# Weight loads on ScalarE's queue, early transposes on TensorE, and a new order of the work in a cross-attention and expert kernel

### Which function is being tuned?

```python
# x (8, 112, 256), ctx (8, 375, 256), float32 throughout
def xattn(q, kv, Wq, Wkv, Wc):            # 16 heads of 16
    qp = q @ Wq.T
    scores = qp @ kv.T                     # (8, 112, 375)
    idx = argmax(scores, axis=-1)
    mem = kv[idx]                          # best context row of each token
    mk, mv = split(mem @ Wkv.T, 2)         # one key and one value head, shared by all heads
    logits = heads(qp) @ mk.T * 0.25       # (8, 16, 112, 112)
    return (softmax(logits) @ mv).merged() @ Wc.T

def ffn(x, gate_w, wg, wu, wd, swg, swu, swd):   # 8 experts of 352, top 2, shared of 704
    w = top2_weights(softmax(x @ gate_w.T))
    y = sum_e(w[:, e] * ((silu(x @ wg[e]) * (x @ wu[e])) @ wd[e]))
    return y + (silu(x @ swg) * (x @ swu)) @ swd

x = x + xattn(layernorm(x), ctx, Wq, Wkv, Wc)
x = x + ffn(layernorm(x), ...)
```

### What was edited?

The loads of Wq, Wkv, the gate's weights and Wc are issued by ScalarE at its start. TensorE transposes the identity matrix ten times as soon as it is made, then Wq when it has landed, then the identity five times more, then half of the first context, and then the first normalised rows. The results of the identity's transposes are not used. GpSimd makes its constants ahead of the third part's deviations, and VectorE takes the third part's statistics behind the second part's normalisation; its best row of sequence 0 comes ahead of the third part's normalisation. The order of the steps of all four engines is changed throughout the attention, the shared feed-forward and the splitting of the weights. The operations of the later phases are the same.

```diff
@@ sync
             load_x(0)
             load_x(1)
-            sp.dma_start(wq_sb[:, :, :], Wq.rearrange("(c p) d -> p c d", p=P)).then_inc(wq_landed, 16)
             load_ctx(0)
             load_x(2)
-            sp.dma_start(wkv_sb[:, :], Wkv[:, :]).then_inc(attn_w_landed, 16)
-            sp.dma_start(gw_sb[:, :], gate_w[:, :]).then_inc(attn_w_landed, 16)
-            sp.dma_start(wc_sb[:, :, :], Wc.rearrange("(c p) d -> p c d", p=P)).then_inc(attn_w_landed, 16)
             for b in range(1, 4):
                 load_ctx(b)
@@ gpsimd
-            for b0, b1 in PARTS:
+            def deviations(part):
+                b0, b1 = PARTS[part]
                 pool.wait_ge(ln1_stats, b1)
                 inv_deviation(ln_mv[:, b0:b1, 1], ln_rstd[:, b0:b1]).then_inc(ln1_rstd, 1)
...
+            def constants():
...
+            deviations(0)
+            deviations(1)
+            constants()
+            deviations(2)
             gather_best(0)
@@ tensor
+            def warm_up(n):
+
+                for _ in range(n):
+                    transpose(bank(A0, P, P), ident[:, :])
+
             pe.wait_ge(consts_ready, 1)
+            warm_up(10)
             pe.wait_ge(wq_landed, 16)
+            transpose_square(M0, wq_sb)
+            warm_up(5)
+            ctx_transpose(0, 1)
             tokens_transpose(0)
-            transpose_square(M0, wq_sb)
+            ctx_transpose(0, 0)
+            pe.wait_ge(kvT_sb[1], 1)
+            transpose_small()
+            queries(0, 0)
+            queries(0, 1)
             tokens_transpose(1)
-            ctx_transpose(0, 0)
-            queries(0, 0)
-            ctx_transpose(0, 1)
-            queries(0, 1)
+            scores(0)
             queries(1, 0)
-            scores(0)
-            queries(1, 1)
-            transpose_small()
-            pe.wait_ge(q_sb, 4)
-            tokens_transpose(2)
+            transpose_square(M1, wc_sb)
             pe.wait_ge(w_T, 3)
             ctx_transpose(1, 1)
             pe.wait_ge(best_at_ready, 1)
             ctx_transpose(1, 0)
-            transpose_square(M1, wc_sb)
+            queries(1, 1)
             pe.wait_ge(kvT_sb[1], 2)
             ctx_transpose(2, 1)
             scores(1)
-            queries(2, 0)
-            best_transpose(0)
+            pe.wait_ge(q_sb, 4)
+            tokens_transpose(2)
             pe.wait_ge(kvT_sb[1], 3)
             ctx_transpose(3, 1)
+            best_transpose(0)
             pe.wait_ge(best_at_ready, 2)
             ctx_transpose(2, 0)
+            queries(2, 0)
...
@@ scalar
+            act.dma_start(wq_sb[:, :, :], Wq.rearrange("(c p) d -> p c d", p=P)).then_inc(wq_landed, 16)
+            act.dma_start(wkv_sb[:, :], Wkv[:, :]).then_inc(attn_w_landed, 16)
+            act.dma_start(gw_sb[:, :], gate_w[:, :]).then_inc(attn_w_landed, 16)
+            act.dma_start(wc_sb[:, :, :], Wc.rearrange("(c p) d -> p c d", p=P)).then_inc(attn_w_landed, 16)
...
@@ vector
-            for b in range(B // 2):
-                stats1(b)
+
+            def stats_of(part):
+                for b in range(*PARTS[part]):
+                    stats1(b)
...
-            norm1(0)
-            norm1(1)
-            for b in range(B // 2, B):
-                stats1(b)
...
+            stats_of(0)
+            stats_of(1)
+            norm1(0)
+            mask_heads()
+            norm1(1)
+            stats_of(2)
             best_row(0)
+            norm1(2)
             best_row(1)
```

More of the change, by code:

```diff
@@ L429, in _ @@
[L429 to L434, removed]
@@ L444, in _ @@
-            link(nc.gpsimd.memset(before_e[:, :, :], 1.0))
-            nc.gpsimd.affine_select(out=before_e[:, :, :], in_=before_e[:, :, :], compare_op=ALU.is_gt, fill=0.0, base=0,
-                                    pattern=[[1, E], [-1, E]], channel_multiplier=0).then_inc(consts_ready, 1)
+            def constants():
+                nc.gpsimd.iota(iota_p[:, :], [[1, P]], base=0, channel_multiplier=0,
+                               allow_small_or_imprecise_dtypes=True).then_inc(consts_ready, 1)
+                nc.gpsimd.iota(iota_tile[:, :], [[1, TILES]], base=0, channel_multiplier=0,
+                               allow_small_or_imprecise_dtypes=True).then_inc(consts_ready, 1)
+                nc.gpsimd.iota(iota_e[:, :], [[1, E]], base=0, channel_multiplier=0,
+                               allow_small_or_imprecise_dtypes=True).then_inc(consts_ready, 1)
+                nc.gpsimd.iota(row_limit[:, :], [[P, 7]], base=0, channel_multiplier=0,
+                               allow_small_or_imprecise_dtypes=True).then_inc(consts_ready, 1)
+                nc.gpsimd.iota(row_code[:, 0, :, :], [[1, K], [0, B]], base=0, channel_multiplier=K,
+                               allow_small_or_imprecise_dtypes=True)
+                nc.gpsimd.iota(row_code[:, 1, :, :], [[0, K], [1, B]], base=-NO_SEQ, channel_multiplier=0,
+                               allow_small_or_imprecise_dtypes=True).then_inc(consts_ready, 1)
+                nc.gpsimd.memset(ones_t[:, :], 1.0).then_inc(consts_ready, 1)
+                link(nc.gpsimd.memset(earlier_t[:, :], 1.0))
+                nc.gpsimd.affine_select(out=earlier_t[:, :], in_=earlier_t[:, :], compare_op=ALU.is_gt, fill=0.0, base=0,
+                                        pattern=[[1, L]], channel_multiplier=-1).then_inc(consts_ready, 1)
+                link(nc.gpsimd.memset(before_e[:, :, :], 1.0))
+                nc.gpsimd.affine_select(out=before_e[:, :, :], in_=before_e[:, :, :], compare_op=ALU.is_gt, fill=0.0, base=0,
+                                        pattern=[[1, E], [-1, E]], channel_multiplier=0).then_inc(consts_ready, 1)
@@ L817, in _ @@
             logits(1, 1)
+            scores(4)
             attend(0, 1)
             keys_values(2)
-            scores(4)
             probs_transpose(1, 0)
+            pe.wait_ge(kvT_sb[1], 6)
+            ctx_transpose(6, 1)
             pe.wait_ge(kv_sb, 3)
@@ L826, in _ @@
             logits(2, 0)
-            attend(1, 0)
+            heads_transpose(0)
             pe.wait_ge(best_at_ready, 5)
             ctx_transpose(5, 0)
-            heads_transpose(0)
             pe.wait_ge(probsT_sb[1], 2)
             logits(2, 1)
-            attend(1, 1)
             pe.wait_ge(headsT_sb, 1)
             best_transpose(3)
-            pe.wait_ge(kvT_sb[1], 6)
+            scores(5)
+            attend(1, 1)
+            attend(1, 0)
+            probs_transpose(2, 0)
+            keys_values(3)
+            pe.wait_ge(kvT_sb[1], 7)
             project(0)
-            keys_values(3)
-            scores(5)
             probs_transpose(2, 1)
-            probs_transpose(2, 0)
             pe.wait_ge(kv_sb, 4)
@@ L845, in _ @@
             ctx_transpose(6, 0)
-            pe.wait_ge(probsT_sb[1], 3)
-            logits(3, 1)
-            heads_transpose(1)
             pe.wait_ge(probsT_sb[0], 3)
             logits(3, 0)
+            heads_transpose(1)
+            attend(2, 0)
+            attend(2, 1)
             pe.wait_ge(headsT_sb, 2)
             normed_transpose(0)
-            attend(2, 1)
-            attend(2, 0)
+            logits(3, 1)
             pe.wait_ge(hnT_sb, 1)
             best_transpose(4)
+            scores(6)
+            keys_values(4)
+            probs_transpose(3, 0)
             pe.wait_ge(x2_ready, 1)
             project(1)
-            keys_values(4)
             probs_transpose(3, 1)
-            pe.wait_ge(avT_sb, 3)
-            gate(0)
-            pe.wait_ge(kv_sb, 5)
+            pe.wait_ge(probsT_sb[0], 4)
+            logits(4, 0)
             attended_transpose(2)
-            probs_transpose(3, 0)
             pe.wait_ge(probsT_sb[1], 4)
             logits(4, 1)
+            heads_transpose(2)
             pe.wait_ge(x2_ready, 2)
[L869 to L872, removed]
+            ctx_transpose(7, 1)
+            attend(3, 0)
             pe.wait_ge(headsT_sb, 3)
             normed_transpose(1)
-            attend(3, 0)
+            gate(0)
             attend(3, 1)
+            pe.wait_ge(best_at_ready, 7)
+            ctx_transpose(7, 0)
             pe.wait_ge(hnT_sb, 2)
             best_transpose(5)
-            scores(6)
+            pe.wait_ge(kvT_sb[1], 8)
+            project(2)
             keys_values(5)
             probs_transpose(4, 1)
-            probs_transpose(4, 0)
+            pe.wait_ge(avT_sb, 4)
+            gate(1)
             pe.wait_ge(kv_sb, 6)
             attended_transpose(3)
[L885 to L890, removed]
+            probs_transpose(4, 0)
             pe.wait_ge(probsT_sb[1], 5)
@@ L902, in _ @@
             best_transpose(6)
+            probs_transpose(5, 1)
+            keys_values(6)
+            pe.wait_ge(x2_ready, 3)
             project(3)
-            keys_values(6)
-            probs_transpose(5, 1)
             pe.wait_ge(avT_sb, 5)
@@ L917, in _ @@
             normed_transpose(3)
+            attend(5, 1)
+            pe.wait_ge(x2_ready, 4)
```

(185 more changed lines are left out.)

80 lines of the change are left out of this document (31 added, 49 removed).

### What does the profiler show before the change?

The page is one execution under the profiler, slowest core; times in us unless marked ns, Lnnn a source line. Parts: engine busy times, 40 slices in busy tenths (PEclk is TensorE's granted clock), DMA queues, the critical chain, the costliest instruction groups (busy, mean ns, idle before and its releaser), DMA issues.

```text
span 247.2 us, 4488 instructions
## 1 busy us (share of the span) xinstructions
PE 220.5 (89%) x1478; PEld 179.7 (73%) x1479; DVE 160.6 (65%) x349; ACT 115.1 (47%) x211; POOL 95.0 (38%) x127
## 2 busy tenths in 40 slices
PE   0899979999999999999999999999999999998200
PEld 0886556567757758888986667899999999998100
DVE  6553759887888766448968997454655555554264
ACT  2445465548555776417619900433334333433241
POOL 3171136854336134470065000065565556322342
PEclk9999999999999999999999999999999999999955
DMA  6915999535050930010022000012212233100094
GB/s 183 247 59 167 301 351 310 173 119 175 0 192 24 321 124 0 19 41 0 0 66 86 0 0 0 3 57 68 79 59 77 63 70 73 42 15 0 14 290 143
DMA packets 18930, 24.79 MB, mean 100 GB/s; under 512 B 2271, under 2 KB 16127, under 8 KB 18912
## 3 DMA queue, kind: packets, MB, share of 16 engines
q1 hardware_dynamic: 16512, 19.04, 25.1%
q0 software_dynamic: 2400, 5.51, 7.9%
HBM read 20.87 MB, written 4.59 MB: 103 GB/s over the span
## 4 chain that ended last, share of the span: by engine, by line
PE 86%; DMA 7%; DVE 2%; issue 1%; SPq 1%; ACT 1%; POOL 0%; POOLq 0%; DVEq 0%
PE ps L543 18%; PE ps L733 17%; PE ps L674 12%; PE ps L701 9%; PE ps L756 9%; PE ps L613 5%; PE ps L588 4%; PE ps L629 3%; DMA kv_room<-in_ctx,best_at 3%; PE ps L649 3%; PE ps L573 2%; DMA wg_sb<-expert_rows 2%; PE ps L602 1%; DMA x_all<-in_x 1%; PE ps L662 1%
## 5 line engine op out<-in xcount | busy, mean ns | idle before, releaser
L516 POOL DMA_INDIRECT expert_rows<-y_sb,put_at x21 | 21.2, 1007 | 59.2 <-DVE y_sb L1509 59.2
L1493 DVE TENSOR_TENSOR hid<-ps,g_silu 128x352 f32<-128x352 f32 x21 | 11.0, 525 | 20.8 <-PE ps L733 20.8
L701 PE MATMUL ps<-swd_sb,ctx_sb 128*112 128x256 f32 (+1 forms) x96 | 23.6, 393 | 0.0
L1395 DVE TENSOR_REDUCE logit_max<-ps 112x8 f32<-112x896 f32 x16 | 17.4, 1087 | 8.6 <-PE ps L613 8.6
L1060 ACT ACTIVATE attn_both<-ps 112x896 f32<-112x896 f32 (+2 forms) x22 | 16.6, 779 | 10.9 <-PE ps L543 10.9
L701 PEld LDWEIGHTS ps<-swd_sb,ctx_sb 128*112 128x112 f32 (+1 forms) x96 | 15.7, 176 | 7.6 <-issue 4.5
L1060 ACT ACTIVATE hidT_hi<-ps 128x384 fp32r<-128x384 f32 x21 | 10.3, 491 | 22.0 <-PE ps L543 22.0
L1165 ACT ACTIVATE g_silu<-ps 128x352 f32<-128x352 f32 x21 | 9.8, 464 | 21.5 <-PE ps L733 21.5
L509 POOL DMA_INDIRECT xg<-normed_tokens,get_at x12 | 12.1, 1012 | 17.8 <-DVE get_at L1488 14.5
L1396 DVE TENSOR_TENSOR attn_both<-ps,logit_max 112x896 f32<-112x896 f32 x16 | 17.5, 1092 | 0.5
L1502 DVE TENSOR_TENSOR hidT_lo<-ps,hidT_hi 128x384 fp32r<-128x384 f32 x21 | 11.7, 558 | 8.8 <-ACT hidT_hi L1060 8.8
(11 more groups left out here) (180 smaller groups left out, 563.5 us busy)
## 6 DMA issues: line engine op xcount, KB each, us to landing
wg_sb<-in_L_ffn_wg SPq DMA_DIRECT2D x8, 352.0 KB
wu_sb<-in_L_ffn_wu SPq DMA_DIRECT2D x8, 352.0 KB
ctx_sb<-in_ctx SPq DMA_DIRECT2D x8, 256.0 KB
wd_sb<-in_L_ffn_wd SPq DMA_DIRECT2D x8, 256.0 KB
wg_sb<-expert_rows SPq DMA_DIRECT2D x8, 224.0 KB, 4.5
ctx_sb<-in_ctx SPq DMA_DIRECT2D x8, 119.0 KB
normed_tokens<-xn SPq DMA_DIRECT2D x8, 112.0 KB, 3.7
out<-xn SPq DMA_DIRECT2D x8, 112.0 KB, 2.0
```

The costliest lines, as they stand in the source:

```text
L516: pool.indirect_dma_start(out=y_dram[:, :], out_offset=bass.IndirectOffsetOnAxis(ap=put_at[:, i:i + 1], axis=0), in_=y_sb[i % RING][:, :], ...
L701: last = mm(bank(DOWN_BANK[b % len(DOWN_BANK)], L, D), shT[0:w, c, b * L:(b + 1) * L], swd_sb[0:w, c, :], start=c == 0, stop=c == SC - 1)
L1395: link(V.tensor_reduce(lm, part, AX_X, ALU.max))
```

### What were the times without the change?

| | |
|---|---|
| median of 3 runs | 249.13 us (248.05 to 251.16) |
| profiled execution | 249.11 us, span 247.2 us |
| TensorE matmuls | 220.5 us busy (89%) |
| VectorE | 160.6 us busy (65%) |
| ScalarE | 115.1 us busy (47%) |
| GpSimd | 95.0 us busy (38%) |
| mean granted clock of TensorE | 0.974 |
| chain that ended last | PE 86%, DMA 7%, DVE 2% |
| DMA queues | 24.79 MB moved, mean 100 GB/s |

### What did the forecast say?

The span was taken as bound by TensorE, so its start decides: minus 2.2 us for the earlier fast rate, minus 0.6 us for Wq's transposes, 0 for the added transposes, together minus 2.8 us, 246.3 us, range 244.3 to 249.2 us.

### What happened to the run time?

The edit cost 1.1% of the run time.

The changed kernel takes 251.47 us (median of 20 runs, 250.21 to 253.98), the kernel before 249.19 us on the same chip (median of 20). The ratio is 1.0108, with a 95% interval of 1.0086 to 1.0130: slower by 1.1%, where 246.3 us, 1.1% faster, was predicted, with a range that ended at 249.2 us. The profiled execution has a span of 249.7 us, against 247.2 us before.

What follows compares the result with a forecast made beforehand.

Steps and rivals of the forecast that it cites:

- The added transposes bring the fast rate before the first rows come: TensorE's idle start: filled with transposes of the identity and Wq, it brings the fast rate before the first normalised rows.
- 4.72 us at the low rate become 2.52 us, minus 2.2 us: TensorE from first transpose (6.82 us) to the queries' end (11.54 us): slow stretch shortened by ratio 1.87, minus 2.2 us.
- that wait: Attention, behind the third gather of best rows (7.47 us among bulk loads): left as is, gather and loads moving ahead together.
- The Wq transposes leave the path: Start of TensorE: Wq's transposes no longer stand on the path behind the rows, minus 0.6 us at the fast rate.
- The redone orders give little, since TensorE has hardly any gaps: Changed step orders: where TensorE is always busy, an order changes only gaps, and there are hardly any; little gain.
- The way in which it might end slower: Start: Wq's second queue makes rows 0.5 us late; bulk loads delay gathers by TensorE's gain plus 1 us; 250.6 us.

### Why was the prediction wrong?

The predicted 246.3 us were 249.1 us minus 2.2 us for an earlier fast rate and minus 0.6 us for Wq's transposes off the path. Measured: 251.5 us, slower by 1.1% (0.9 to 1.3%).

**The main cause: TensorE's low rate at the start was not shortened but lasted longer, and the later orders added a loss of their own.** With 28 transposes of the identity instead of 15, and nothing else changed, the fast rate was there at 5.14 us and not at 15.0 us, and the kernel fell from 1.0108 to 1.0012 of the old time, 2.4 us. With only the start changed, the kernel took 1.0085 of the old time (1.0047 to 1.0122); with only the later orders changed, 1.0049 (1.0008 to 1.0091). In the traces, the loss against the old kernel is 0.8 us up to the third best row and 1.3 us from there to the shared down projection.

- **"The added transposes bring the fast rate before the first rows come."** This step failed. They ran from 1.59 us, ten and then five, with idle time of 0.88 and 1.18 us behind them, and the fast rate came near 15.0 us instead of 12.3 us. Without any of the fifteen the kernel took 251.73 us, and the fast rate came at 14.9 us: they did nothing that the time shows. With 14 ahead of Wq and 14 behind it, the granted clock rose at 4.53 us, behind 2.9 us of transposes without a break and ahead of the first gap; the ten of the changed kernel, 2.40 us, were followed by a gap, and the rate stayed low. The Trainium skill, "TensorE: Matmul & The Clock Gate", What's actually happening, says that the throttled state is the default and that activity releases it; the traces agree in that every start here began at the low rate and left it behind work.

- **"4.72 us at the low rate become 2.52 us, minus 2.2 us."** The direction held once the rate did come early, the way to the time did not. The slow stretch of the old kernel ended at 12.3 us and not at 11.54 us, so it was 5.5 us long, and the same sum gives minus 2.6 us; in another trace of the old start it ended at 10.2 us. With the 28 transposes the third best row was taken up at 32.13 us, 1.96 us earlier than in the old kernel. Only 0.7 us of that is TensorE's earlier arrival. The other 1.3 us came from the gather of that row, which took 6.0 us instead of 7.47 us and no longer held TensorE up. The forecast had left that wait as it was. That 1.96 us lie near the forecast is in part luck: in the trace of the old start whose fast rate came 2.1 us sooner, the gather took 7.92 us, and the third best row was taken up only 0.16 us sooner.

- **"The Wq transposes leave the path."** They did, but a wait came in their place. Half of the first context was put ahead of the first normalised rows in TensorE's order, and it landed at 8.2 us, after those rows were ready (7.5 us). TensorE's first transpose of the rows went from 6.82 us to 8.91 us. The prediction took no account of this place in the order. What it costs by itself was not timed.

- **"The redone orders give little, since TensorE has hardly any gaps."** This step failed as well. With the old start and only the later orders new, the kernel was slower by 0.49% (0.08 to 0.91%). With the new start and the old later orders, the stretch from the third best row to the shared down projection took 95.80 us, as before the change (95.81); with the new orders it took 97.06 to 97.12 us in four traces. A TensorE that is busy all the time is not indifferent to order: a group that uses the whole array pays 0.14 to 0.19 us more behind logits or attends, which use a part of it, and there are 25 such places instead of 18. That these places are the 1.3 us is an estimate from rows and not shown by a time: with seven of them removed TensorE's busy time fell by 0.93 us, but waits took its place, and the kernel took 251.50 us, no less.

- **The way in which it might end slower** named the loads of Wq that take bandwidth from the first part of x, and gathers held back by the bulk loads. The rows did come late, at 7.5 us instead of 6.7 us, but by the second part of x: VectorE took the first part at 4.04 us instead of 3.92, the second at 6.00 us instead of 5.01, and it takes the statistics of both before it normalises the first. It was not what cost: with the loads back on SyncE's queue x came earlier, and the kernel still took 1.0082 of the old time. The Trainium skill, "DMA: Bandwidth & Descriptors", Issuing engines are not separate DMA queues, says that transfers issued by different engines run on the same 16 DMA engines and interleave; the traces agree, as the second part of x came 1 us later when Wq was issued beside it. The gathers were not held back: the third took 6.50 us instead of 7.47, and the wait for it became shorter, 0.60 us instead of 1.35 us, which took 0.75 us off the loss.

What stays open: why the fast rate came so late in the changed kernel. From the second gap on, at 8.23 us, TensorE worked without a gap that its rows show and still ran slow for 6.8 us, longer than the 5.5 us and 3.4 us in the two traces of the old start; in all five traces with the ten and five transposes or none it came at 14.4 to 15.1 us. The 28 transposes were timed with both pieces longer, and the longer first piece alone was not. Why the third gather took 6.0 to 7.0 us with the new start and 7.5 and 7.9 us with the old one is not shown either. Not timed was a start as with 28 transposes in front of the old later orders.

### What carries over to other kernels?

Transposes that only wake TensorE have to be counted against the fast rate, not against the idle time: in the timeline, read when durations of one shape fall, and see whether the first piece reaches that far. Here the ten did not, and the 14 did. See in TensorE's order whether data still on its way stands ahead of data that is ready: here that put the first rows back by 2.1 us, at a cost not timed by itself. A forecast that speeds up one part has to follow the next wait too, since here a gather decided what the earlier rate was worth. Where TensorE is busy all the time, count the places where full-array work follows matmuls of a partial array, and weigh each against the waits that a move opens elsewhere.

### What did the runs show of the hardware?

The column of the granted clock says 1.00 in the first 14 us, while a 224-column matmul takes nearly twice its later time (3.35 us for eight, against 1.75 us). The record behind the column begins only when the clock rises, in seven of the eight traces beside the matmul whose duration changes (12.33 us in the kernel before, 15.00 us in the changed one). At the start the rate has to be read from durations of one shape. Later the column agrees with the durations: behind a wait of 2.02 us it fell to 0.50, the level of 1.2 GHz, from 34 to 37.5 us, and a matmul group took 1.70 us instead of 0.93. Waits of 1.33 and 1.35 us at the fast rate were not followed by such a fall in the traces here.

TensorE left the low rate behind nothing but transposes of the identity (4.53 us, with 28 of them). With one and the same start it left it at 12.3 us in one trace and at 10.2 us in another.

A busy time of 100% hid 1.3 us in 97. The exposed weight loads show only as longer pieces of the chain, and as idle time of the weight-loading row ahead of a full-array group.
